# Blocks of x loaded over their low halves, and sums of x blocks made on GpSimd, in a conditioned FFN with adapters

### Which function is being tuned?

```python
# x (8, 256, 1024); W_gate, W_up (2752, 1024); W_down (1024, 2752); rank-16 adapters chosen by itok
gate = x @ W_gate.T + 0.5 * (x @ A_gate[id].T) @ B_gate[id].T
up   = x @ W_up.T   + 0.5 * (x @ A_up[id].T)   @ B_up[id].T
act  = silu(gate) * up
down = act @ W_down.T + 0.5 * (act @ A_down[id].T) @ B_down[id].T
# on down: router over 8 experts, top 2, softmax, rank-16 experts
w_full = top2_softmax(down @ gate_w.T)
res  = down @ base_w.T + base_b + 2 * sum_e w_full[e] * (down @ lora_A[e].T) @ lora_B[e].T
out  = x + res
```

### What was edited?

The raw x blocks are loaded into the place of their own low halves in `xr`, so that all four sets of plain blocks can be loaded at the start, without a wait for a buffer. GpSimd, in place of VectorE, makes all sums of x blocks: in the first group from these raw blocks (VectorE may overwrite a raw block only when GpSimd has read it), in the second group during the down projection of the first chunk, from loads into `x_tmp`, with the sums stored to `t_d` in DRAM and loaded back. The plain blocks and T1 of the second group are loaded and split during the down projection of the second chunk. In the first gate-and-up step of a group the product S4, which takes a plain block, comes third. In the opening stage TensorE does the remainder of two blocks before the adapters. GpSimd clears `r_mv`, all of it, where VectorE cleared parts.

```diff
 A11, A12, S2, S1, S3, S4, A22 = range(7)
+FIRST_ORDER = (A11, A12, S4, S2, S1, S3, A22)
...
+        xr_at = place[0]
         xr = sb("xr", [P, 7, 2, HK, TOK], f32r)
+        x_raw = [[at(f"x_raw{g}_{kk}", [P, TOK], fp32, xr_at + ((2 * g + 1) * HK + kk) * TOK * 4)[:] for kk in range(HK)] for g in range(7)]
...
-        xst = at("xst", [P, 8, TOK], fp32, stage_at)
+        t3_raw = at("t3_raw", [P, HK, TOK], fp32, stage_at)
...
+        adn_at = place[0]
+        x_tmp = at("x_tmp", [P, 5, TOK], fp32, adn_at)
...
-            def x_block(s, stage_, kk, b):
-                buf = xbuf(stage_, kk, b)
-                c, k = 2 * s + (b in (B12, B22)), kk + HK * (b in (B21, B22))
-                sp.dma_start(xst[:, buf], x_t[c, k]).then_inc(xst_full[buf], 16)
-
             def x_plain(s, kk):
-                if kk >= 2:
-                    sp.wait_ge(t_ready[T1 if s else T4], HK * s + kk - 1)
                 for b in PLAIN:
-                    x_block(s, "plain", kk, b)
-
-            def x_sums(kk):
-                if kk < 2:
-                    sp.wait_ge(t_ready[T1], HK + 2 + kk + 1)
-                else:
-                    sp.wait_ge(t_ready[T4], HK + kk - 1)
-                for b in (B12, B22, B11, B21):
-                    x_block(1, "sums", kk, b)
-
-            def x_late(s):
+                    c, k = 2 * s + (b in (B12, B22)), kk + HK * (b in (B21, B22))
+                    sp.dma_start(x_raw[b][kk], x_t[c, k]).then_inc(x_full[kk][b], 16)
+
+            def x_for_sums(s, kk):
+                if kk > 0:
+                    sp.wait_ge(tmp_stored, 64 * kk)
+                for b in PLAIN:
+                    c, k = 2 * s + (b in (B12, B22)), kk + HK * (b in (B21, B22))
+                    sp.dma_start(x_tmp[:, b], x_t[c, k]).then_inc(tmp_full, 16)
+
+            def x_sum(g):
                 for kk in range(HK):
-                    sp.wait_ge(t_ready[T4], HK * s + 3 + kk // 2)
-                    x_block(s, "late", kk, B12)
-                    x_block(s, "late", kk, B22)
+                    x_sum_tile(g, kk)
+
+            def x_sum_tile(g, kk):
+                sp.dma_start(x_raw[g][kk], t_d[T_SLOT[g], kk]).then_inc(t_full[g][kk], 16)
...
+                adn_units(s, which[s])
                 if s > 0:
-                    x_sums(2)
-                    x_sums(3)
-                adn_units(s, which[s])
-                x_late(s)
+                    sp.wait_ge(slab_used, s * OPS)
+                    x_sum(T2)
+                    x_sum(T4)
+                    sp.wait_ge(slab_used, s * OPS + O_GU)
+                    x_sum(T3)
                 gate_up(s, 1)
...
+                        if s + 1 < SUPERS and t == 0 and q in (4, 8, 11, 15):
+                            x_for_sums(s + 1, (4, 8, 11, 15).index(q))
+                        if s + 1 < SUPERS and t == 1 and q in (1, 4, 7, 10):
+                            kk = (1, 4, 7, 10).index(q)
+                            if kk == 0:
+                                sp.wait_ge(tmp_stored, 64 * HK)
+                            x_plain(s + 1, kk)
+                            x_sum_tile(T1, kk)
                     tail = t == 1 and s + 1 < SUPERS
                     unit(s, U_B[t], w_stream[W_LOW])
                     unit(s, U_B[t] + 1, w_stream[W_BASE])
-                    unit(s, U_B[t] + 2, w_stream[W_BASE + 1])
+                    for m in range(1, KT):
+                        unit(s, U_B[t] + 1 + m, w_stream[W_BASE + m])
                     if tail:
-                        sp.wait_ge(slab_used, s * OPS + O_B[1])
-                        x_plain(s + 1, 0)
-                        x_plain(s + 1, 1)
-                    for m in range(2, KT):
-                        unit(s, U_B[t] + 1 + m, w_stream[W_BASE + m])
-                        if tail and m == 2:
-                            x_plain(s + 1, 2)
-                        if tail and m == 3:
-                            x_plain(s + 1, 3)
-                        if tail and m == 5:
-                            x_sums(0)
-                    if tail:
-                        x_sums(1)
                         which[s + 1] = adapters(s + 1)
                         unit(s + 1, U_REM, w_stream[W_REM])
                         agu_unit(s + 1, which[s + 1])
...
+            def x_sums_first(kk):
+                for b in PLAIN:
+                    pool.wait_ge(x_full[kk][b], 16)
+                b11, b12, b21, b22 = (x_raw[b][kk] for b in PLAIN)
+                pool.tensor_tensor(x_raw[T1][kk], b12, b11, ALU.subtract).then_inc(t_calc[T1], 1)
+                pool.tensor_tensor(t3_raw[:, kk], b22, b12, ALU.subtract).then_inc(t_calc[T3], 1)
+                pool.wait_ge(t_calc[T1], kk + 1)
+                pool.tensor_tensor(x_raw[T2][kk], b22, x_raw[T1][kk], ALU.subtract).then_inc(t_calc[T2], 1)
+                pool.wait_ge(t_calc[T2], kk + 1)
+                pool.tensor_tensor(x_raw[T4][kk], b21, x_raw[T2][kk], ALU.subtract).then_inc(t_calc[T4], 1)
+
+            def x_sums_next(kk):
+                pool.wait_ge(tmp_full, 64 * (kk + 1))
+                b11, b12, b21, b22, t3 = (x_tmp[:, n] for n in range(5))
+                pool.tensor_tensor(t3, b22, b12, ALU.subtract).then_inc(tmp_step, 1)
+                pool.wait_ge(tmp_step, 4 * kk + 1)
+                pool.tensor_tensor(b12, b12, b11, ALU.subtract).then_inc(tmp_step, 1)
+                pool.dma_start(t_d[T_SLOT[T3], kk], t3).then_inc(tmp_stored, 16)
+                pool.wait_ge(tmp_step, 4 * kk + 2)
+                pool.tensor_tensor(b22, b22, b12, ALU.subtract).then_inc(tmp_step, 1)
+                pool.dma_start(t_d[T_SLOT[T1], kk], b12).then_inc(tmp_stored, 16)
+                pool.wait_ge(tmp_step, 4 * kk + 3)
+                pool.tensor_tensor(b21, b21, b22, ALU.subtract).then_inc(tmp_step, 1)
+                pool.dma_start(t_d[T_SLOT[T2], kk], b22).then_inc(tmp_stored, 16)
+                pool.wait_ge(tmp_step, 4 * kk + 4)
+                pool.dma_start(t_d[T_SLOT[T4], kk], b21).then_inc(tmp_stored, 16)
+
+            for kk in range(HK):
+                x_sums_first(kk)
+            pool.memset(r_mv[:].bitcast(fp32), 0.0).then_inc(zeroed, 1)
             for s in range(SUPERS):
+                if s > 0:
+                    pool.wait_ge(out_done, 2 * s * KT)
+                    pool.memset(r_mv[:, 2:4].bitcast(fp32), 0.0).then_inc(zeroed, 1)
                 for i in range(FT):
                     store_act(s, i, 0)
                     store_act(s, i, 1)
                     if i == 0:
                         store_rem(s, 0)
                         store_rem(s, 1)
+                if s + 1 < SUPERS:
+                    for kk in range(HK):
+                        x_sums_next(kk)
...
+                    ae.wait_ge(x_full[kk][b], 16 * (s + 1))
+                    rnd(xr[:, b, 0, kk], x_raw[b][kk]).then_inc(xp_hi, 1)
+
+            def x_sum(s, g, kk):
+                if s == 0:
+                    ae.wait_ge(t_calc[g], kk + 1)
+                else:
+                    ae.wait_ge(t_full[g][kk], 16)
+                src = t3_raw[:, kk] if s == 0 and g == T3 else x_raw[g][kk]
+                rnd(xr[:, g, 0, kk], src).then_inc(t_hi[g], 1)
...
-            x_sums_first(0)
+            for g in (T2, T1, T4):
+                x_sum(0, g, 0)
+            hi(4)
             x_plain(0, 2)
-            x_sums_first(1)
-            hi(4)
+            for g in (T2, T1, T4):
+                x_sum(0, g, 1)
+            hi(5)
             x_plain(0, 3)
+            x_sum(0, T2, 2)
+            x_sum(0, T2, 3)
+            x_sum(0, T1, 2)
+            x_sum(0, T1, 3)
             ae.wait_ge(const_full, 32)
             rnd(cgu[:].rearrange("p a n -> p (a n)"), to_split_sb[:, C_GU:C_GU + 2 * P])
             rnd(cdn[:].rearrange("p a n -> p (a n)"), to_split_sb[:, C_DN:C_DN + 2 * P])
             rnd(gw[:, :, 0:EXPERTS], eight(to_split_sb[:, C_GATE:C_GATE + KT * EXPERTS], EXPERTS)).then_inc(const_hi, 1)
-            x_sums_first(2)
-            x_sums_first(3)
 
             for s in range(SUPERS):
                 at0 = s * OPS
-                hi(at0 + 5)
                 if s > 0:
-                    ae.wait_ge(slab_used, at0)
-                    x_sums(0)
-                    x_sums(1)
+                    hi(at0 + 5)
+                hi(at0 + 6)
                 b_entry(s, 0)
                 b_entry(s, 1)
                 if s > 0:
-                    x_sums(2)
-                    x_sums(3)
-                hi(at0 + 6)
+                    for g in (T2, T4):
+                        for kk in range(HK):
+                            x_sum(s, g, kk)
                 hi(at0 + 7)
                 hi(at0 + 8)
+                if s == 0:
+                    x_sum(0, T4, 2)
...
             def x_plain(s, kk):
-                for b in PLAIN:
+                for b in (B11, B12, B21, B22):
                     ve.wait_ge(xp_hi, 4 * (HK * s + kk) + b + 1)
```

(214 more changed lines are left out.)

55 lines of the change are left out of this document (22 added, 33 removed).

### Where does the old version spend its time?

One profiled execution on the slowest core, in us unless ns is written; L12 is line 12 of the kernel. 1 busy time (PEld: TensorE's weight loads), 2 busy tenths in 40 slices (PEclk: granted clock), 3 DMA queues, 4 the chain that ended last, 5 costly groups with the idle time before them and its releaser, 6 DMA issues.

```text
span 1721.0 us, 19410 instructions
## 1 busy us (share of the span) xinstructions
PE 1660.9 (97%) x7244; PEld 1351.1 (79%) x7244; DVE 873.3 (51%) x1447; ACT 615.3 (36%) x1068; POOL 81.5 (5%) x155
## 2 busy tenths in 40 slices
PE   6699999999999999999797999999999999999999
PEld 4588888888878878887575888888888788788877
DVE  6866665666543243223567666555665432432242
ACT  4544434434332232223325434334434322322231
POOL 0000000000000001000010000000000000020001
PEclk8899999999999999999898999999999999999999
DMA  5333333333246535653463433333332566365532
GB/s 184 110 123 117 120 117 121 122 113 111 98 153 245 196 116 202 213 204 133 146 221 122 155 113 110 111 110 111 111 110 98 191 233 211 99 215 202 206 117 80
DMA packets 80383, 252.65 MB, mean 147 GB/s; under 512 B 10082, under 2 KB 12258, under 8 KB 80290
## 3 DMA queue, kind: packets, MB, share of 16 engines
q1 hardware_dynamic: 62834, 189.80, 33.6%
q0 software_dynamic: 17456, 61.61, 9.6%
HBM read 197.90 MB, written 53.48 MB: 146 GB/s over the span
## 4 chain that ended last, share of the span: by engine, by line
PE 90%; DVE 4%; DMA 3%; SPq 1%; ACT 1%; issue 1%; DVEq 0%; ACTq 0%
PE bank L1122 89%; DMA raw<-in_w_stream 2%; DVE xr L737 1%; DMA xst<-in_x_t 1%; SPq L314 1%; DVE w L737 0%; ACT xr L477 0%; DMA out<-ev 0%; DVE xst L789 0%; DVE r_mv L841 0%; ACT w L477 0%; SPq L278 0%; ACT r_mv L477 0%; DVE xst L820 0%; PE bank L1345 0%
## 5 line engine op out<-in xcount | busy, mean ns | idle before, releaser
L1122 PE MATMUL bank<-xr,w 128*128 128x512 f32 x4552 | 1084.8, 393 | 19.6 <-DVE xr L737 17.2
L1122 PEld LDWEIGHTS bank<-xr,w 128*128 128x128 f32 x4552 | 862.0, 190 | 210.2 <-issue 11.5
L737 DVE TENSOR_TENSOR w<-raw,w 128x512 fp32r<-128x512 f32 (+1 forms) x386 | 263.2, 685 | 513.5 <-ACT w L477 513.5
L1122 PE MATMUL bank<-stage,w 128*128 128x512 f32 x2080 | 477.3, 389 | 0.0
L1122 PEld LDWEIGHTS bank<-stage,w 128*128 128x128 f32 x2080 | 390.5, 188 | 81.2
L477 ACT ACTIVATE w<-raw 128x512 fp32r<-128x512 f32 (+1 forms) x386 | 239.1, 624 | 542.0 <-PE bank L1122 467.7
L737 DVE TENSOR_TENSOR w<-s_tmp,w 128x512 fp32r<-128x512 f32 x168 | 115.4, 688 | 183.9 <-ACT w L477 183.9
L477 ACT ACTIVATE ev<-bank 128x512 f32<-128x512 f32 x126 | 75.3, 598 | 254.9 <-PE bank L1122 254.9
L477 ACT ACTIVATE w<-s_tmp 128x512 fp32r<-128x512 f32 x168 | 104.8, 626 | 109.8 <-DVE s_tmp L775 56.1
L443 POOL DMA_DIRECT2D act_d<-stage x84 | 44.9, 534 | 929.4 <-DVE stage L737 929.3
L1122 PE MATMUL bank<-r_mv,b_st 128*128 128x512 f32 x208 | 73.1, 389 | 0.0
(11 more groups left out here) (85 smaller groups left out, 637.3 us busy)
## 6 DMA issues: line engine op xcount, KB each, us to landing
raw<-in_w_stream SPq DMA_DIRECT2D x210, 512.0 KB, 4.5
act_d<-stage POOLq DMA_DIRECT2D x84, 512.0 KB, 4.9
stage<-act_d SPq DMA_DIRECT2D x82, 512.0 KB, 3.7
xst<-in_x_t SPq DMA_DIRECT2D x64, 256.0 KB, 4.1
b_raw<-in_b_gu SPq DMA_DIRECT2D x88, 128.0 KB, 2.6
ev<-in_x_t POOLq DMA_DIRECT2D x32, 256.0 KB, 4.2
out<-ev POOLq DMA_DIRECT2D x31, 256.0 KB, 2.6
b_raw<-in_b_dn SPq DMA_DIRECT2D x8, 256.0 KB, 7.2
```

The costliest lines, as they stand in the source:

```text
L737: return ve.tensor_tensor(dst, src, high.bitcast(fp32), ALU.subtract)
L1122: return pe.matmul(ps, left, right, start=start, stop=stop, skip_group_check=True)
```

### How long did it take before?

| | |
|---|---|
| median of 3 runs | 1720.28 us (1718.68 to 1721.68) |
| the profiled execution | 1722.83 us, of which the span 1721.0 us |
| TensorE busy | 1660.9 us, 97% |
| VectorE busy | 873.3 us, 51% |
| ScalarE busy | 615.3 us, 36% |
| GpSimd busy | 81.5 us, 5% |
| moved by DMA | 252.65 MB, mean 147 GB/s |
| TensorE waits in 0 to 75 us | for `xr` low halves 17.2 us, for `phl` 13.6 us, for `r_mv` 0.7 us |
| TensorE waits in 800 to 950 us | for `phl` 15.8 us, for the router 7.9 us, for `r_mv` 0.7 us |

### What did the forecast say?

TensorE was taken to bound the kernel nearly everywhere, except where x is split, with VectorE full there. Gains of 15 + 8 + 10 + 7 less 4 gave 36 us, so 1684 us, within 1668 to 1702.

### Did it help?

Faster: a run takes 1.7% less time than it did.

The changed kernel takes 1690.96 us (median of 4 runs, 1688.48 to 1692.05), the kernel before, on the same chips, 1719.97 us (4 runs, the three of the page before and one more). The ratio is 0.9829, with a 95% interval of 0.9812 to 0.9846: 29.0 us, or 1.7%, faster. The two profiled executions are further apart than the medians, with spans of 1721.0 and 1686.7 us (34.3 us), since the one of before belongs to a run of 1722.83 us, above all its timed ones, and the one of after to the fastest of its runs, 1688.48 us.

What follows compares the result with a forecast made beforehand.

Steps and rivals of the forecast that it cites:

- start of the first group: Opening of the first group, where x is split: some 15 us won of its 31 us of TensorE waits.
- second chunk's base projection, with the router: Router's stage in the second chunk's base projection: all 8 us of TensorE's waits won.
- start of the second group: Second group's start: 10 us won of about 16 us, with eight splits of sums (5.5 us) still ahead.
- clock, everywhere: TensorE's clock, low after gaps: some 7 us given back, of some 14 us put as its share of the loss.
- slower work beside GpSimd, more transfers: Set against the gains: 4 us for slower VectorE work beside GpSimd and for extra transfers.
- the 7 us ahead of the first matmul: Kernel's opening: 7 us of the about 68 us lost, claimed not to be in TensorE's listed waits.
- some 34 operations of 0.69 us: VectorE work left ahead of the first group's sum products: 23 us, with GpSimd's 16 sums beside it.
- My price of one sum on GpSimd: First group's 16 sums of x blocks on GpSimd: guessed at 1.2 to 2 us for one.
- The slower outcome that I named: First group delayed by GpSimd sums over 3 us slowing VectorE, weights held in SyncE's queue: 1735 us; slower given 0.05.

### Why was the prediction right in its range, and where its reasons were wrong?

**The outcome.** I forecast 1684 us, 36 us faster, within 1668 to 1702; measured were 1690.96 us, 29.0 us faster. In the profiled pair (34.3 us apart) TensorE's waits fell from 56.9 to 32.7 us, and its busy time for the same 7244 matmuls fell by 10.3 us, which the clock gave back. By place:

| | forecast, us | TensorE's waits, before and after | waits won | won in all, with the clock |
|---|---|---|---|---|
| start of the first group | 15 | 31.5, 25.6 | 5.9 | 8.2 |
| second chunk's base projection, with the router | 8 | 12.2, 0 | 12.2 | 17.9 |
| start of the second group | 10 | 12.2, 6.0 | 6.2 | 8.3 |
| clock, everywhere | 7 | | | 10.3, in the rows above |
| slower work beside GpSimd, more transfers | -4 | | | in the rows above |

The first term was put far too large, and the second and the clock too small. That the sum came near is in part luck: the misses had opposite signs. Two readings were wrong as well. The wait of 4.3 us for `phl` at 850 us belongs to the base projection, and I had counted it to the second group's start (about 16 us there, where 12.2 were). And the 7 us ahead of the first matmul, which I said were not in the waits, are in them: 7.6 of the 17.2 us for low halves of x.

**The main cause, and the step that failed.** I wrote that wherever TensorE waits VectorE is the full engine, and that moving the second group's splits to a stage where VectorE has room wins the router's 8 us and some clock. For the base projection of the second chunk, where most of the gain was, the place was right and the reason was not: VectorE was busy there for 23.4 of 44 us. With those splits put back into the base projection the kernel took 1690.37 us, as if nothing had been undone. What cost the time was a wait in SyncE's queue: the next x blocks could only be loaded when a tile of the buffer was free, that is after the low half of a sum of x blocks (T1), and the base weights stood behind them in the same queue. The weights came late, so their splits came late, and with them the splits of x on which the next wait stood: ScalarE waited 26.2 us for weights in four times. With the x loads back in that place and the wait on T1 kept, the kernel took 1702.36 us and the stretch grew by 12.6 us; with the wait alone taken out, 1691.45 us (10.9 us less) and no growth. So 12.6 of the 17.9 us are shown to be this wait, more than anything else in the change brought. The load of each block into a place of its own removes it. My sum had no term for that wait. The other 5.3 us were not isolated; in the kernel before, the loads for the sums of the second group stood in the same queue behind waits of the same kind (a third one, until 847.72 us), which is the likely home of them, but that is argued from the trace.

**The first group: a term of the wrong size.** Here VectorE is the engine that sets the pace, as I wrote, but I gave this start 15 us, and set only 4 us against the whole change for slower work beside GpSimd. It won 8.2 us, and of its first 40 us TensorE lost half, not a third. I let VectorE need 23 us for some 34 operations of 0.69 us; in the trace after, some 31 operations between 5.6 and 42.0 us, up to the last low half of a plain block, keep it busy for 32.9 us. My price of one sum on GpSimd, 1.2 to 2 us, held (1.25 to 1.74 us). What I took as relief was none: while GpSimd sums, a low half on VectorE takes 1.70 us in place of 0.62, so the two engines take turns. With the 16 sums given back to VectorE the kernel took 1685.98 us, the last low half of a plain block ended at 35.4 us, and the first down-adapter product came 3.5 us earlier. With 16 spare sums on GpSimd added to that, it took 1699.78 us. So the gain of this start comes in spite of the move to GpSimd.

A price that I left out is ahead of the first matmul: it starts at 12.28 us, where it started at 7.60. A low half now overwrites its raw block, so it has to wait for the sums that read that block, 3.6 us ahead of the first one. With the sums on VectorE the first matmul starts at 11.46 us, so most of this price belongs to the sums going first and not to GpSimd.

That the gain of this start comes from the plain blocks all being loaded at once and from the clearing being gone from VectorE (12 small ones, 3.3 us in both groups) is what the two traces suggest; neither was undone alone, nor was the new order in which TensorE opens, with the remainder of two blocks ahead of the adapters.

The Trainium skill, SBUF — State Buffer, section "SBUF: two separate sides", says that VectorE and GpSimd share one pair of ports under an exclusive lock that is held for a whole instruction, also when VectorE's operation has two inputs in SBUF and GpSimd's reads SBUF. The traces agree: VectorE's 1.70 us is its own 0.62 plus most of a GpSimd sum, and both sides here read two tiles. Beside GpSimd's clearing of `r_mv` (34.79 to 36.59 us in the trace after), which reads nothing, the low halves that start at 35.31, 35.9 and 36.5 us take 0.68 us each. Whether a GpSimd operation that reads one tile slows VectorE was not tried.

**The start of the second group.** I gave it 10 us, and it won 8.3, of which 6.2 are waits: TensorE's longest wait there for `phl` fell from 11.3 to 1.7 us, and 3.6 us of waits for ScalarE's copies `ev` are new. Here the sums are made on GpSimd in a stage in which VectorE has room, and come back by a load. The splits of weights on VectorE rose from 685 to 719 ns in the mean over the kernel, with no wait of TensorE in the down stage to show for it. No run took this part alone.

**The order of the products.** I counted nothing for taking the product S4 third, and it brings nothing: with S4 put back to sixth place, the first down-adapter products stand within 0.3 us of where they were. The kernel took 1686.87 us, so the early S4 may cost some 3.5 us; the intervals of the two ratios touch.

**The clock.** I counted 7 us back for it, and TensorE's busy time fell by 10.3 us. At 850 us TensorE did 10 matmuls in 5 us at a clock of 0.51 in the kernel before, and does 24 there now; by place, the clock is what the last two columns of the table differ by, 2.3, 5.7 and 2.1 us. The low stretch at 850 us came right behind a wait of TensorE of 4.3 us. The Trainium skill, TensorE: Matmul & The Clock Gate, section "Terms", has a monitor that watches how busy TensorE is and gates its clock, and the trace agrees.

**The other side.** The slower outcome that I named, at 1735 us, needed sums of over 3 us. Its mechanism (GpSimd slows VectorE beside it) was real; the loads for the second group held up no weights.

### What carries over to other kernels?

When TensorE waits for a split, follow the wait one engine further: the engine that made the split may have waited for a transfer, and the transfer for a semaphore ahead of it in the issuing engine's queue. A wait for a free buffer belongs behind the loads that don't need it, or the buffer in a place of its own; the bytes themselves cost nothing here. Moving an operation with two inputs from a full VectorE to GpSimd pays only where VectorE has room at that moment: beside a full VectorE here, one GpSimd sum held up one VectorE operation by about 1.1 us, more than the 0.6 us it took off.

### What did the runs show of the hardware that I had not expected?

- VectorE and GpSimd, both with two inputs of 128x512 float32, take turns by whole instructions: VectorE's go from 0.62 to 1.70 us each, GpSimd's from 1.26 to about 1.7 us. The data need have nothing in common, as the spare sums on tiles of zeros show. A clearing on GpSimd, which reads nothing, left VectorE's at their 0.68 us.
- A wait of 8.4 us of ScalarE for one slab of weights left TensorE without a wait (the program splits slabs five ahead); three such waits in a row, 21.5 us together, made it wait 8.1 us.
- Behind a wait of TensorE of 2.05 to 2.09 us, the same product of 12 matmuls took 4.5 to 4.6 us in eight of twelve places and 3.0 us in the other four, in the profiles of the six kernels that have that wait: the clock fell behind a wait of one and the same length in some executions and not in others.
